# GpSimd counts each indirect transfer and waits for the count of the last but one

## The edit

GpSimd increments `pool_turn` ahead of every indirect transfer, and waits ahead of transfer n (counted from 0) until the count is n. [...]

```diff
                 for i in range(TILES * c, TILES * c + TILES):
                     for k in range(2):
+                        if i:
+                            pool.wait_ge(pool_turn, 2 * i + k)
+                        g_.sem_inc(pool_turn, 1)
                         pool.indirect_dma_start(out=xs_dram.ap(), ...)
...
             for z in range(STEP):
                 pool.wait_ge(yb_ready, z + 1 + 2)
+                pool.wait_ge(pool_turn, 2 * NT + z)
+                g_.sem_inc(pool_turn, 1)
                 send_block(z)
             with pool.Fori(0, LOOPS) as it:
                 for z in range(UNROLL):
                     pool.wait_ge(yb_ready, it * UNROLL + (STEP + z + 1 + 2))
+                    pool.wait_ge(pool_turn, it * UNROLL + (2 * NT + STEP + z))
                     g_.sem_inc(pool_turn, 1)
                     send_block(z % STEP)
```

## The computation

```python
def reference(...):
    x = x + _L0_attn_ref(_layernorm(x), ...)
    x = x + _L0_ffn_ref(_layernorm(x), ...)
    return x
# in _L0_ffn_ref
    def _ffn(xn, rw, W1, W2):
        ms = jnp.mean(xn * xn, axis=-1, keepdims=True)
        h = xn * jax.lax.rsqrt(ms + RMS_EPS) * rw
        return jax.nn.silu(h @ W1) @ W2
    gates = jax.nn.softmax(xf @ router_w, axis=-1)
    top_v, top_i = jax.lax.top_k(gates, TOP_K)          # TOP_K = 2
    masked = jnp.zeros_like(gates).at[jnp.arange(N)[:, None], top_i].set(top_v)
    masked = masked / (masked.sum(axis=-1, keepdims=True) + EPS)
    routed = jax.vmap(lambda rw_, W1_, W2_: _ffn(xf, rw_, W1_, W2_))(rms_w, w1, w2)     # 14 experts, 128 -> 256 -> 128
    routed_out = jnp.einsum('end,ne->nd', routed, masked)
    shared = jax.vmap(lambda rw_, W1_, W2_: _ffn(xf, rw_, W1_, W2_))(rms_w_s, w1_s, w2_s).sum(0)
```

## The kernel as it stood

| | |
|---|---|
| time, median of 3 runs | 429.13 us (427.31 to 434.46) |
| the profiled execution | 427.26 us, span 425.5 us |
| busy: PE, DVE, ACT, POOL | 289.3, 223.5, 173.4, 174.2 us |
| L588, scatter of routed rows | 64 transfers, 63.1 us busy, 986 ns each |
| L594, scatter of results | 78 transfers, 77.3 us busy, 992 ns each |

### One profiled run, no edit

One profiled execution on the slowest core, in us unless ns is written; L12 is line 12 of the kernel. 1 busy time (PEld: TensorE's weight loads), 2 busy tenths in 40 slices (PEclk: granted clock), 3 DMA queues, 4 the chain that ended last, 5 costly groups with the idle time before them and its releaser, 6 DMA issues.

```text
span 425.5 us, 9219 instructions
## 1 busy us (share of the span) xinstructions
PE 289.3 (68%) x2810; PEld 254.0 (60%) x2810; DVE 223.5 (53%) x833; ACT 173.4 (41%) x360; POOL 174.2 (41%) x231
## 2 busy tenths in 40 slices
PE   2935747349776585659496699988878787888400
PEld 1935636347454463547385599887777777777400
DVE  7999928981176447455753031344343434343436
ACT  1583734997555355335441222422323232323100
POOL 2792000007103465447657200455464646565600
PEclk9975868859897888897656599989999999999955
DMA  6840177999000110111112122122222323232179
GB/s 173 285 185 2 34 193 213 255 305 252 0 0 16 37 51 31 33 38 52 39 40 67 59 64 52 32 77 72 69 75 59 82 63 89 56 81 61 34 268 324
DMA packets 54576, 41.67 MB, mean 98 GB/s; under 512 B 6247, under 2 KB 50940, under 8 KB 54032
## 3 DMA queue, kind: packets, MB, share of 16 engines
q1 hardware_dynamic: 47552, 29.77, 24.8%
q0 software_dynamic: 4544, 8.47, 6.2%
q10 hardware_dynamic: 2448, 3.03, 2.0%
HBM read 29.14 MB, written 13.02 MB: 99 GB/s over the span
## 4 chain that ended last, share of the span: by engine, by line
DVE 25%; PE 23%; another core or an unknown queue 14%; issue 14%; DVEq 9%; ACT 9%; DMA 3%; SPq 1%; POOLq 0%; POOL 0%; ACTq 0%
DVEq L950 6%; PE bank L1484 4%; PE bank L1465 3%; ACT x_sb L1092 3%; DVE area L971 2%; PE bank L1301 2%; DVE u L704 2%; PE bank L1568 2%; PE bank L1579 2%; ACT s_bd L1104 2%; PE bank L1289 2%; DVE stats L655 1%; DVE v L951 1%; PE bank L1413 1%
## 5 line engine op out<-in xcount | busy, mean ns | idle before, releaser
L594 POOL DMA_INDIRECT y_dram<-area,ybi x78 | 77.3, 992 | 90.8 <-DVE area L971 71.3
L588 POOL DMA_INDIRECT xs_dram<-area x64 | 63.1, 986 | 63.5 <-issue 41.0
L951 DVE COPY v<-v 128x512 f32 x84 | 39.4, 468 | 29.2 <-issue 29.1
L1568 PE MATMUL bank<-xn,v 128*128 128x128 f32 x320 | 44.9, 283 | 12.3 <-DVE v L951 11.3
L1568 PEld LDWEIGHTS bank<-xn,v 128*128 128x128 f32 x320 | 38.8, 191 | 17.3 <-issue 8.6
L1579 PE MATMUL bank<-v,xn 128*128 128x128 f32 x312 | 42.0, 278 | 0.6 <-ACT xn L1230 0.6
L1230 ACT ACTIVATE xn<-bank 128x512 f32<-128x512 f32 x40 | 24.1, 602 | 37.8 <-PE bank L1568 15.5
L1579 PEld LDWEIGHTS bank<-v,xn 128*128 128x128 f32 x312 | 38.6, 195 | 1.3 <-DVE area L971 1.3
L970 DVE COPY ybi<-area 128x2 uint32<-128x2 uint32 x39 | 6.8, 174 | 55.3 <-remote 38.4
L1225 ACT COPY xn<-bank 128x256 f32<-128x256 f32 x41 | 15.1, 371 | 42.8 <-PE bank L1559 21.8
L1413 PE MATMUL bank<-wT,v 128*128 128x128 f32 x64 | 14.3, 392 | 21.4 <-DVE v L782 21.4
(11 more groups left out here) (296 smaller groups left out, 652.9 us busy)
## 6 DMA issues: line engine op xcount, KB each, us to landing
area<-kp_dram SPq DMA_DIRECT2D x12, 512.0 KB, 6.9
area<-xs_dram SPq DMA_DIRECT2D x84, 65.0 KB
x_sb<-in_L_attn_x SPq DMA_DIRECT2D x4, 512.0 KB, 7.7
area<-ab_dram SPq DMA_DIRECT2D x2, 1024.0 KB, 6.0
xn<-ab_dram SPq DMA_DIRECT2D x2, 1024.0 KB, 11.1
xn<-kp_dram SPq DMA_DIRECT2D x4, 512.0 KB, 6.4
area<-y_dram SPq DMA_DIRECT2D x4, 512.0 KB, 8.0
area<-y_dram ACTq DMA_DIRECT2D x4, 512.0 KB, 8.3
```

The lines of the kernel that those rows point to most:

```text
L588: pool.indirect_dma_start(out=xs_dram.ap(), out_offset=bass.IndirectOffsetOnAxis(ap=pos[:, k, i:i + 1], axis=0), in_=hx[:, i, k, :], in_of ...
L594: pool.indirect_dma_start(out=y_dram.ap(), out_offset=bass.IndirectOffsetOnAxis(ap=ybi[:, z:z + 1].bitcast(U32), axis=0), in_=yb[:, z, :], ...
L951: v.tensor_copy(wc[:, z % STEP], v1_flat.rearrange("p (w m) -> p w m", w=2)[:, :, bass.ds(r, HID)]).then_inc(wc_ready, 1)
L1568: last = mm(bank[2 + p % 2][:, HID * j + P * c:HID * j + P * c + P], wc[:, (2 * p + j) % STEP, 1, P * c:P * c + P], xsT[:, p % 3, P * j:P ...
```

## On the chip

New time over old: 1.0094, so slower.

| | before | after |
|---|---|---|
| median of 26 runs | 429.02 us (422.93 to 439.17) | 431.65 us (427.84 to 437.55) |
| ratio | | 1.0094, 95% interval 1.006 to 1.0128 |
| the profiled execution | 427.26 us, span 425.5 us | 436.4 us, span 434.6 us |

The change makes the kernel a little slower, by 2.6 us of the medians or 0.9% by the ratio.

The account below looks back on a forecast made before the run. GpSimd's transfer backlog was taken to hold back semaphores: 36 us possible in the second stage at 1.28 us pitch, some 15 us lost in first-stage waits. Only 21 us was taken off 429, giving 408 us, range 380 to 437.

Parts of the forecast that it names:

- the new wait leaves at most one transfer ahead of the one that runs: GpSimd's queue, both stages: a wait before 141 transfers was to let about one transfer wait behind the running one.
- So a backlog of transfers in GpSimd's queue seems to hold back semaphores of others: Both indirect-transfer stages: queued transfers delay other engines' signals, a product being taken three microseconds late; perhaps only part of the cause.
- the 21 us: Whole kernel: gain forecast from ending the backlog, below the 36 us of the second stage's pitch limit; faster 0.58.
- the waits: Second stage: VectorE waits 38.4 us for something no engine explains, ending 0.99 us after a run's last transfer.
- the signals are held back by the transfers themselves: Rival for the held-back semaphores: transfers, not the backlog, cause it, and time stays at 429; within 2% 0.27.
- Its other bound: Second stage: were GpSimd's pitch the only limit, 78 x 1.28 = 100 us and not 136, a gain of 36 us.
- the added instructions hidden under the running transfer: GpSimd: the wait should hide under the running transfer's 0.97 us; the loop's transfers keep 1.28 us.
- The other side that the prediction named: Both stages: the count's round trip isn't hidden, giving about 450 us; slower 0.15.
- the half microsecond: Second stage: unhidden round trip of the count, half a microsecond more on each of 78 transfers.
- the 8 us: First stage: 8 us more if the count's round trip isn't hidden, part of the 450 us case.
- The number of new waits: GpSimd's indirect transfers: a wait added before 141 of them, and a count added to 70, as 72 have it.

## Looking back

### Why the prediction was wrong

The forecast was 408 us and faster; measured were 431.65 us against 429.02, ratio 1.0094 (1.006 to 1.0128).

**Main cause of the outcome: the added wait never holds, and the backlog that it was to limit does no harm, so nothing is gained; what is left of the change is a little work of GpSimd's sequencer.** In the changed kernel the last count ran 5.3 us ahead of its own transfer; with a limit that does hold, the median was 425.29 us beside 425.17 for the kernel before on the same chip. The gain was expected because signals of TensorE reach VectorE about 3 us late while GpSimd makes runs of indirect transfers, and a backlog of transfers in GpSimd's queue was taken for the reason. Two steps of that failed.

- That the new wait leaves at most one transfer ahead of the one that runs didn't come true. In the changed kernel the last count of the scatter of rows is made 5.3 us, four transfers, ahead of its own transfer. The counts took 17 ns at the median, were made 0.64 us apart where the transfers came every 1.28 us, and so didn't pass through the transfers' queue.
- "So a backlog of transfers in GpSimd's queue seems to hold back semaphores of others" is the step that cost the 21 us. With the count carried by a no-op that does queue behind the transfers, so that the last one ran 0.3 us ahead of its transfer, the kernel took 425.29 us beside 425.17 us before, and VectorE still took a finished product 2.75 us late, 0.88 us after the end of the last transfer of four. The scatter of rows, where in the changed kernel up to four transfers had waited, took 100.9 us with it and 102.0 before. In the stage of results, from which most of the gain was to come, there was hardly a backlog at all: in the kernel before, the count of a run's last transfer (338.9) ran just as the third started (339.14).

**What does hold the signals back** is transfers that follow on one another. With every second transfer of the loop left out the kernel took 390.77 us beside 428.46 (one run each), the stage of results, from its first transfer to its last, 101.6 us and not 134.6, and VectorE took a product 0.05 us after its end; ahead of the loop, where six transfers still followed on one another, it took one 3.72 us late. With SyncE's loads left out in place of the transfers the stage took 135.0 us. It isn't a wait for a free buffer either: ScalarE, which waits for none in the loop, took a product 2.36 us late. In every kernel with all the transfers most of the late signals come some 1.6 to 2.1 us after the start of the last transfer of a run, whatever the limit. In the kernel before, the last transfer of the program lands 2.11 us after its start:

```profile
404.02 2.11 DMA y_dram<-area,ybi
```

So the release is near the landing. Whether the 0.97 us of a transfer on GpSimd or what follows until it lands stands in the way was not tried, nor whether it is the number of the transfers or their spacing, as leaving out half changes both.

The prediction had read the waits rightly, and it had named this outcome: if the signals are held back by the transfers themselves, the time stays at 429 us. It gave more weight to the backlog. Its other bound, that the stage of results could fall to 100 us, was the pace of 78 transfers of 1.28 us each. That the stage fell to 101.6 us with 42 transfers doesn't confirm it, since those need only 54 us: TensorE was busy for 90% or more of every slice of the page from 282 to 360 us, so it was likely the limit. The nearness of the two numbers is luck.

**Where the loss of 0.6 to 0.9% comes from** is shown only in part. The new wait in the loop has a limit that depends on the pass, and working it out is likely what the sequencer does longer: the instruction of that line starts 0.08 us ahead of the count (407.96 and 408.04). From the end of VectorE's multiply to the first transfer of a run it is 0.87 us after and 0.79 us before (335.79 to 336.58). VectorE starts such a run about 19 times, and 19 x 0.08 = 1.5 us of the measured 2.6. That this spot costs time was tested by enlarging it: with six more counts ahead of each transfer of the loop the gap was 1.26 us and the kernel took 430.28 us in 4 runs, 5.1 us over the median before, for 19 x 0.47 = 8.9 us of delay; the stage grew by 2.5 us in its profile. At the rate of the 5.1 us the change's own delay is worth 0.9 us, an estimate. The prediction had the added instructions hidden under the running transfer: inside a run they are (pitch 1.28 us in all), ahead of its first transfer nothing hides them. The scatter of rows isn't to blame as far as can be seen: with counts and waits there alone the kernel took 425.73 us (425.17 before), and the stage 101.1 us (102.0). With them in the second stage alone it took 423.47 us. Six runs of either can't tell a loss of 2.6 us from none. The remaining 1 to 2 us of the loss stay open.

The other side that the prediction named, a round trip of the count that isn't hidden and 450 us, didn't come either: even with the real limit the median was that of before, and the pitch inside a run stayed 1.28 us. (By the ratio it is 1.0204, 1.0075 to 1.0333, so a small cost isn't ruled out.) No run shows the half microsecond or the 8 us, which were the author's guesses. As it stood that sum was also wrong: half a microsecond on each of 78 transfers is 39 us, and with 8 us more the time would be 476 us and not 450. The number of new waits is 140 and not 141, which changes nothing.

### What to carry to other kernels

Before you throttle a queue with a semaphore, find out who executes the increment: compare the start of the last count with the start of the work that it stands for, and if it is microseconds ahead (5.3 us here), the wait limits nothing. A wait that ends "just after the last transfer of a run" (0.8 to 1.1 us after its end here) says that transfers may stand in the way, not that their queue is too long; leave half of them out, and see. If each transfer already carries a count, the trace before shows how long the queue gets, before anything is changed. Where a loop goes round over a wake-up of GpSimd, fewer and more widely spaced indirect transfers were worth 33 us of a stage of 135 here, and each sequencer instruction ahead of the first one, 0.08 us here, may cost.

### What was not expected of the hardware

- Indirect transfers of GpSimd at a pitch of 1.28 us held back signals from TensorE to VectorE (3.02 us in the changed kernel, 3.72 us ahead of the loop in the one with half the transfers) and to ScalarE (2.36 us). In the rounds shown VectorE's came 0.8 to 1.1 us after the end of the last transfer's row. With transfers 2 to 3 us apart VectorE took a product after 0.05 us.
- A count by GpSimd's sequencer (17 ns at the median) ran up to 5.3 us ahead of its transfer; a no-op through the engine's queue ran 0.3 us ahead of it. Neither changed the pitch of 1.28 us.
- A transfer's row ends before it lands: the one at 404.02 in the kernel before has 0.97 us on GpSimd and lands after 2.11. Its row ends at 404.99; the share of the core's DMA engines (the last column but one) is 0.00 in the half microsecond from 405.0 and 0.05 in the one from 405.5:

```profile
405.00:405.50 0.50, 0.00 (x0) 0.00 (x0) 0.00 (x0) 0.00 (x0) 0.00 (x0) 0.50 0.00 0
405.50:406.00 0.50, 0.00 (x0) 0.00 (x0) 0.00 (x0) 0.00 (x0) 0.00 (x0) 0.50 0.05 1
```
